# Weight decode of a fused attention and feed-forward block: first units inside block 0, row maxima at the head of a group, three units a group, eleven stashed tiles

## The chip, the cores and the metric

One Trainium2 chip, all eight of its cores. Each core does its own share and no core waits for another, so the time of a run is the device time of the slowest core, in microseconds (us). A core has TensorE (PE, with its weight loads shown as PEld), VectorE (DVE), ScalarE (ACT), GpSimd (POOL) and SyncE (SP, which here only starts transfers). Smaller is better.

## What is computed

One transformer block in float32, on 2048 tokens of width 1024:

```python
mod = (silu(c) @ wmod).reshape(1, 6, 1, -1)       # sa, ca, ga, sb, cb, gb; ga, gb clamped away from 0
h = layernorm(x) * (1 + ca) + sa
x = x + ga * attention(h, Wq, Wk, Wv, Wo)         # 32 heads of 32, 8 key/value heads, rope, causal
h = layernorm(x) * (1 + cb) + sb
Wg, Wu, Wd = (dequant4(codes, absmax).T ...)      # NF4[codes] * absmax of its block of 64
y1 = h @ Wg + h @ g_lora_a @ g_lora_b
y2 = h @ Wu + h @ u_lora_a @ u_lora_b
x3 = relu(y1) * y2                                # width 2752
x = x + gb * (x3 @ Wd + x3 @ d_lora_a @ d_lora_b)
```

The codes are int32, one of sixteen values each, and the sixteen levels are not evenly spaced.

## The kernel before

**Shares.** A core owns two tiles of 128 tokens, one early and one late. It computes keys and values for all 2048 tokens, in 8 blocks of 256, and queries, attention and the feed-forward for its own 256.

**Block stage** (`for b in range(NBLK)`, lines 717 to 757 on ACT, 952 to 971 on DVE). In block b, PE makes keys and values of block b and transposes the normalised tokens of block b+1; ACT copies each transposed piece to `h` with scale and shift (`modulate`, L643), and PE can be only two pieces ahead of it. Block 0 also makes the four queries. Beside this, 32 tiles of `wmod` are loaded (from ACT's queue, `reload_mods`, a ring of six), scaled by DVE or ACT, and summed by POOL.

**Attention** (8 groups, one key/value head each, of `NS` = 17 steps). In step s, PE makes transposed scores (`scores`, L1274 to L1280), ACT takes their exponential (L782), and PE multiplies by the values of step s-2 (`values`, L1296). `scores` of a step waits for the exponential of two steps before. The exponential's shift is the row maximum, an extra row of `qs`. So in the same steps PE also makes nine `score_block`s of the next group (in two PSUM buffers), DVE takes their maxima (`row_max`, L998 to L1013), PE transposes the eight columns of maxima (`turn_max`, step `TURN_AT`), DVE copies them to `mrow` (`copy_max`, L1020), ACT sends them by a DMA into row 96 of `qs` (`store_max`, step `MAX_OUT_AT`, L770), and step 0 of the next group waits until it has landed. DVE divides a finished group by its sums (`divide`, L1031 to L1046).

**Decode.** The 22 tiles of the feed-forward's width have three matrices each: 66 units of 128x1024. A unit costs ACT six passes in a row (`line`, L619; each waits for the one before), then DVE three (`decode`: L835, L838, L855), of which the last writes the weights. Units have four buffers. `load_unit(n)` on SP waits until unit n-4 has been decoded, stores it to HBM if it is one of the stashed, and loads codes and scales of unit n. ACT's first pass of unit n waits for these codes and for the decode of unit n-4. ACT is `LEAD` = 2 units ahead of DVE in the counting: `ahead` turns a stage's range of units into the same range plus two. The stages' shares are written out by hand: `UNITS_IN_BLOCK`, `UNITS_IN_GROUP`, `UNITS_BEFORE_X1`, and the rest is spread by a planner over the 22 feed-forward steps (`units_of_step`).

Before, ACT does units 0 and 1 ahead of block 0 (`lines(range(LEAD))`, L719), one unit in each block and two in each group, at fixed steps (`LINES_AT` = 4 and 11: six steps each, one pass in each). DVE decodes between the row maxima (`DECODE_AT`) and divides after the sixth (`DIVIDE_AT`). Tiles 0 to 7 (24 units) are stashed and read back in the feed-forward; the other 42 units are decoded straight into its rings, two of them ahead of it and 40 beside it.

**Feed-forward.** Step i: PE makes gate and up of tile FEED[i] (L1363, L1367) and, two steps later, its part of down (L1374, L1379). ACT takes the relu (L817), DVE the product (L1095). Both have decode passes of later units ahead of these in their order.

## Time and profile before

| | us |
|---|---|
| median of 3 runs (lowest to highest) | 972.16 (967.32 to 973.5) |
| the profiled execution, its own time | 968.73 |
| its span on the slowest core, core 3 | 966.9 |
| spans of the other seven cores | 939.5 to 956.1 |
| busy on core 3: PE, ACT, DVE, POOL | 820.9, 595.0, 527.1, 118.2 |

The profiler's records of core 3 are read. Its span runs from the first instruction to the last, 1.8 us less than the device time of that execution. A row of a timeline is: start, duration, engine, line of the kernel, operation, output and inputs with their shape, count, and in brackets the idle time of the engine just before and what ended it. "SPq" and "ACTq" are transfers being issued from a queue, not being carried.

### The profile page before, as it was taken

The numbers are of one execution on the slowest core, as the hardware profiler recorded it, in microseconds if no ns is written. First come the engines' busy times: TensorE is split into PE (matmuls) and PEld (weight loads), VectorE is DVE, ScalarE is ACT, GpSimd is POOL, SyncE is SP. The second block draws the span as 40 slices with busy tenths as digits, with TensorE's granted clock in tenths as the row PEclk, the third lists the DMA queues.
The fourth block names the chain that finished last, engine by engine and source line by source line (L and its number), as shares of the span: only waits on it lengthen the run. The fifth ranks groups of instructions, "written<-read, shape, count | busy, mean of one in ns | idle before, by whom it ended". The sixth has DMA issues, their size and how long they took to land.

```text
span 966.9 us, 8813 instructions; the slowest of 8 cores (939.5 to 966.9 us)
## 1 busy us (share of the span) xinstructions
PE 820.9 (85%) x3024; PEld 505.1 (52%) x3024; DVE 527.1 (55%) x770; ACT 595.0 (62%) x759; POOL 118.2 (12%) x103
## 2 busy tenths in 40 slices
PE   5571979887875699889899799977999999998997
PEld 3361868766754344335344253334666666565652
DVE  5421868888974338266474468364454544555412
ACT  1026417556823266375474557849999999999910
POOL 0000546666660000000000000000000000000000
PEclk9765999999995699799897899987999999999998
DMA  8987379999759963746637325347575766675301
GB/s 267 319 237 174 111 207 297 271 263 274 204 135 233 196 182 104 166 143 154 165 116 176 94 65 177 118 120 217 149 207 161 211 193 182 191 200 154 121 1 43
DMA packets 114525, 169.19 MB, mean 175 GB/s; under 512 B 56400, under 2 KB 79840, under 8 KB 113584
## 3 DMA queue, kind: packets, MB, share of 16 engines
q1 hardware_dynamic: 106576, 140.24, 54.5%
q10 hardware_dynamic: 7808, 28.35, 8.8%
q8 instruction: 24, 0.39, 0.2%
q14 instruction: 21, 0.17, 0.1%
q0 software_dynamic: 96, 0.04, 0.0%
HBM read 143.78 MB, written 24.77 MB: 174 GB/s over the span
## 4 chain that ended last, share of the span: by engine, by line
PE 37%; ACT 24%; DMA 14%; DVE 12%; issue 6%; SPq 4%; POOL 1%; ACTq 0%; DVEq 0%
ACT dec_sb L619 23%; PE ps L1296 9%; DMA wm_sb<-wmod_d 4%; DMA qs_sb<-mrow_sb 4%; PE ps L1363 4%; DMA xn_sb<-x_d 3%; PE ps L1274 3%; PE ps L1158 3%; PE ps L1324 3%; PE ps L1379 3%; PE ps L1247 2%; PE ps L1277 2%; PE ps L1186 2%; DMA cod_sb<-ucodes_d 2%; DVE ctx_t_sb L1046 1%
## 5 line engine op out<-in xcount | busy, mean ns | idle before, releaser
L619 ACT ACTIVATE dec_sb<-dec_sb,cuts_sb 128x1024 f32<-128x1024 f32 (+1 forms) x330 | 372.7, 1136 | 6.7
L1363 PE MATMUL ps<-h_sb,gu_ring_sb 128*128 128x256 f32 (+1 forms) x704 | 163.3, 385 | 2.9 <-ACT z_sb L809 2.9
L782 ACT ACTIVATE pt_sb<-ps 128x512 f32<-128x512 f32 x136 | 81.1, 597 | 134.6 <-PE ps L1274 55.8
L1363 PEld LDWEIGHTS ps<-h_sb,gu_ring_sb 128*128 128x128 f32 (+1 forms) x704 | 131.1, 189 | 38.7 <-issue 17.1
L590 POOL TENSOR_TENSOR wm_sb<-wm_sb 128x512 f32<-128x512 f32 x64 | 94.6, 1478 | 162.1 <-DVE wm_sb L870 157.3
L1296 PE MATMUL ps<-pt_sb,v_fix_sb 128*64 128x512 f32 x160 | 95.8, 686 | 0.0
L619 ACT ACTIVATE dec_sb<-cod_sb,cuts_sb 128x1024 f32<-128x1024 int32 (+1 forms) x66 | 74.2, 1127 | 29.7 <-DMA cod_sb<-ucodes_d 17.0
L835 DVE TENSOR_SCALAR cod_sb<-cod_sb 128x1024 f32<-128x1024 int32 (+1 forms) x66 | 46.0, 697 | 80.9 <-ACT dec_sb L619 80.6
L998 DVE TENSOR_REDUCE cand_sb<-ps 128x1 f32<-128x1024 f32 x32 | 39.1, 1221 | 93.4 <-PE ps L1241 93.2
L1379 PE MATMUL ps<-d_ring_sb,x_sb 128*128 128x512 f32 (+1 forms) x176 | 84.4, 623 | 0.0
L838 DVE SCALAR_TENSOR_TENSOR dec_sb<-cod_sb,dec_sb 128x1024 f32<-128x1024 f32 (+1 forms) x66 | 83.0, 1258 | 1.8
L1277 PE MATMUL ps<-qs_sb,ks_sb 97*128 97x512 f32 x80 | 49.4, 618 | 27.4 <-DMA qs_sb<-mrow_sb 27.4
L1186 PE MATMUL ps<-wkv_sb,h_sb 128*128 128x256 f32 x256 | 68.3, 410 | 0.8 <-ACT v_st_sb L668 0.8
L1171 PE MATMUL ps<-h_sb,wkv_sb 128*128 128x256 f32 x256 | 68.8, 412 | 0.0
L1146 PE MATMUL ps<-ident_sb,xn_sb 128*128 128x128 f32 x128 | 28.8, 317 | 40.3 <-ACT h_sb L643 40.1
L1000 DVE TENSOR_REDUCE var_max_sb<-ps 128x8 f32<-128x1024 f32 x32 | 39.1, 1223 | 38.0 <-PE ps L1247 38.0
L1095 DVE SCALAR_TENSOR_TENSOR x_sb<-relu_sb,ps 128x256 f32<-128x256 f32 (+1 forms) x22 | 9.2, 419 | 89.1 <-ACT relu_sb L817 89.1
L1296 PE MATMUL ps<-pt_sb,v_var_sb 128*128 128x512 f32 x112 | 57.2, 591 | 0.0
L1277 PEld LDWEIGHTS ps<-qs_sb,ks_sb 97*128 97x128 f32 x80 | 16.0, 200 | 78.1 <-issue 26.9
L1379 PEld LDWEIGHTS ps<-d_ring_sb,x_sb 128*128 128x128 f32 (+1 forms) x176 | 32.7, 196 | 43.2 <-issue 43.2
L1186 PEld LDWEIGHTS ps<-wkv_sb,h_sb 128*128 128x128 f32 x256 | 50.3, 207 | 7.6 <-ACT v_st_sb L668 0.9
L1171 PEld LDWEIGHTS ps<-h_sb,wkv_sb 128*128 128x128 f32 x256 | 50.3, 210 | 6.1
(132 smaller groups left out, 1005.2 us busy)
## 6 DMA issues: line engine op xcount, KB each, us to landing
wm_sb<-wmod_d ACTq DMA_DIRECT2D x42, 512.0 KB, 7.7
stash<-dec_sb SPq DMA_DIRECT2D x24, 512.0 KB, 3.0
scl_sb<-dscale_d SPq DMA_DIRECT2D x44, 256.0 KB, 5.7
cod_sb<-gcodes_d SPq DMA_DIRECT2D x21, 512.0 KB, 5.5
scl_sb<-gscale_d SPq DMA_DIRECT2D x42, 256.0 KB, 6.0
cod_sb<-ucodes_d SPq DMA_DIRECT2D x21, 512.0 KB, 4.5
scl_sb<-uscale_d SPq DMA_DIRECT2D x42, 256.0 KB, 5.7
cod_sb<-dcodes_d SPq DMA_DIRECT2D x21, 512.0 KB, 5.1
```

Source lines behind the costliest of these rows:

```text
L590: chain.link(pool.tensor_tensor(w[:, 0:n, :], w[:, 0:n, :], w[:, n:2 * n, :], ALU.add))
L619: ins = act.activation(dec[b][0:rows, 0:cols], source[0:rows, 0:cols], ACT.Prelu, scale=scale, bias=cuts[0:rows, i:i + 1], alpha=alpha)
L782: act.activation(pt[at % PT_RING][:], st_ps[at % 2], ACT.Exp, scale=SCALE).then_inc(p_ready, 1)
L835: dve.tensor_scalar(clamped, code, LEAST, MOST, ALU.max, ALU.min).then_inc(clamp_done, 1)
L838: STT(chained, clamped, CHAIN_ZERO, chained, ALU.add, ALU.subtract).then_inc(t_done, 1)
L998: ins = dve.reduce_max(cand[:, HPG + hh, LOW:LOW + 1], flat, AX_X)
L1171: last = pe.matmul(kq_ps[use % 2][:, part * OWN:(part + 1) * OWN], wkv[:, k, part * P:(part + 1) * P], h[b % 2][:, k, :], start=(k == 0), ...
L1186: last = pe.matmul(v_ps[:, t * DKV:(t + 1) * DKV], h[b % 2][:, k, t * P:(t + 1) * P], wkv[:, k, DKV:2 * DKV], start=(k == 0), stop=(k == K ...
L1277: last = pe.matmul(st_ps[at % 2], ks[b][:, j * P:(j + 1) * P], q[kind == "high"], start=True, stop=not diagonal)
L1296: pe.matmul(to, w, pt[at % PT_RING][:], start=(s < 2), stop=(s == NS - 1), skip_group_check=True).then_inc(p_used, 1)
L1363: last = pe.matmul(out, w[:, k * n:(k + 1) * n], h2[:, k, :], start=(k == 0), stop=False)
L1379: last = pe.matmul(y_ps[t][:, half, :], x3[i % 3][0:n, t * P:(t + 1) * P], d_ring[i % D_RING][0:n, half * HALF:(half + 1) * HALF], start=( ...
```

## The change

Six edits, all in the order of work; the arithmetic stays.

1. Eleven tiles are stashed (33 units). Blocks 1 to 7 decode one unit each and block 0 none (in DVE's counting); a group decodes three. So 31 units are done by the end of attention where it was 24; two more follow, and 33 stand beside the feed-forward where it was 40.
2. ACT's passes for units 0 and 1 move from ahead of block 0 into it: unit 0 between the modulations, unit 1 at its end.
3. Maxima in steps 0 to 8 of a group; `TURN_AT` 13 to 10, `MAX_OUT_AT` 15 to 12.
4. ACT's passes are spread over the 17 steps: 18 of them, so one a step and two in the last.
5. DVE takes all nine maxima, copies them, divides the group before, and then decodes its three units.
6. In the last group ACT does one unit in the steps and two behind them, and DVE divides it after its three decodes.

```diff
-STASHED = 8
+STASHED = 11
-UNITS_IN_BLOCK = (1,) * NBLK
-UNITS_IN_GROUP = (2,) * NKV
+UNITS_IN_BLOCK = (0,) + (1,) * (NBLK - 1)
+UNITS_IN_GROUP = (3,) * NKV
...
-MAX_AT = {s: j for j, s in enumerate((0, 1, 3, 4, 5, 7, 8, 9, 11))}
-TURN_AT = 13
+MAX_AT = {s: j for j, s in enumerate(range(9))}
+TURN_AT = 10
...
-MAX_OUT_AT = 15
+MAX_OUT_AT = 12
...
-DECODE_AT = {1: (0, 0), 2: (0, 1), 3: (0, 2), 6: (1, 0), 7: (1, 1), 8: (1, 2)}
-DIVIDE_AT = 5
-LINES_AT = (4, 11)
...
                 load_x(2)
-                lines(range(LEAD))
                 for b in range(NBLK):
-                    units = ahead(units_of_block, b)
+                    units = ahead(units_of_block, b) if b else range(LEAD)
...
                     units = ahead(units_of_group, g)
+                    if g == NKV - 1:
+                        units = units[:1]
+                    todo = [(n, i) for n in units for i in range(LINES)]
...
-                        for n, first in zip(units[:1] if g == NKV - 1 else units, LINES_AT):
-                            if first <= s < first + LINES:
-                                line(n, s - first)
-                lines(units[1:])
+                        for n, i in todo[len(todo) * s // NS:len(todo) * (s + 1) // NS]:
+                            line(n, i)
+                lines(ahead(units_of_group, NKV - 1)[1:])
...
                     if b < NBLK - 1:
-                        decoded(units[0:1])
+                        decoded(units)
...
                     if b == NBLK - 1:
 
-                        decoded(units[0:1])
+                        decoded(units)
...
-                    decoded(units[1:])
...
                     for j in range(NMAX):
                         if g + 1 < NKV:
                             row_max(g + 1, j)
-                        if j in DECODE_AT:
-                            decode(units[DECODE_AT[j][0]], DECODE_AT[j][1])
-                        if g and j == DIVIDE_AT:
-                            divide(g - 1)
                     if g + 1 < NKV:
                         copy_max(g + 1)
-                    else:
-                        divide(g)
+                    if g:
+                        divide(g - 1)
+                    decoded(units)
+                divide(NKV - 1)
```

## Rows read from the trace of the kernel before

**Rows 1.** Windows: length; PE, PEld, DVE, ACT, POOL busy; clock; DMA share; GB/s.
```profile
62.00:92.20 30.20, 5.51 (x23) 4.26 (x22) 4.49 (x9) 13.16 (x15) 0.00 (x0) 0.61 0.92 218
...
134.80:315.50 180.70, 141.95 (x640) 116.32 (x639) 139.57 (x218) 100.71 (x185) 96.36 (x81) 0.86 0.87 238
315.50:357.10 41.60, 31.16 (x104) 16.11 (x103) 16.93 (x19) 21.97 (x29) 0.00 (x0) 0.82 0.80 187
357.10:590.10 233.00, 206.33 (x642) 96.18 (x642) 134.85 (x202) 131.96 (x174) 0.00 (x0) 0.90 0.52 134
590.10:616.20 26.10, 26.05 (x70) 9.83 (x70) 10.18 (x18) 17.56 (x25) 0.00 (x0) 1.00 0.46 139
...
668.20:892.00 223.80, 217.12 (x799) 143.17 (x800) 109.05 (x120) 215.40 (x203) 0.00 (x0) 0.99 0.67 185
```

**Rows 2.** Timeline, ACT and then PE, blocks 0 and 1.
```profile
80.17 1.15 ACT L619 ACTIVATE dec_sb<-cod_sb,cuts_sb 128x1024 f32<-128x1024 int32 x1 [17.04 <-DMA cod_sb<-ucodes_d]
...
142.09 2.44 ACT L688 ACTIVATE wm_sb<-wm_sb,silu_c_sb 128x128 f32<-128x128 f32 x8 [6.84 <-DMA wm_sb<-wmod_d]
...
92.21 0.69 PE L1146 MATMUL ps<-ident_sb,xn_sb 128*128 128x128 f32 x2 [24.70 <-ACT h_sb L643]
```

**Rows 3.** Timeline, PE: step 0 of two groups, step 9 of the last.
```profile
471.69 0.50 PE L1277 MATMUL ps<-qs_sb,ks_sb 97*128 97x512 f32 x1 [2.43 <-DMA qs_sb<-mrow_sb]
...
590.12 0.50 PE L1277 MATMUL ps<-qs_sb,ks_sb 97*128 97x512 f32 x1 [2.02 <-DMA qs_sb<-mrow_sb]
...
602.91 0.80 PE L1277 MATMUL ps<-qs_sb,ks_sb 97*128 97x512 f32 x1
```

**Rows 4.** Timeline, PE: two score blocks, each with the values matmul behind it.
```profile
443.53 0.63 PE L1241 MATMUL ps<-ks_sb,qs_sb 96*128 96x512 f32 x2
444.09 1.07 PE L1296 MATMUL ps<-pt_sb,v_fix_sb 128*64 128x512 f32 x2
...
445.65 0.22 PE L1243 MATMUL ps<-ks_sb,qs_sb 96*128 96x128 f32 x1
...
446.66 1.02 PE L1296 MATMUL ps<-pt_sb,v_var_sb 128*128 128x512 f32 x2
```

**Rows 5.** Timeline, DVE: a divide and what follows it, a decode.
```profile
453.46 0.71 DVE L1031 STREAM_TRANSPOSE turned_sb<-ps 128x512 f32<-128x512 f32 x1
...
458.60 1.23 DVE L998 TENSOR_REDUCE cand_sb<-ps 128x1 f32<-128x1024 f32 x1
...
598.48 0.69 DVE L835 TENSOR_SCALAR cod_sb<-cod_sb 128x1024 f32<-128x1024 int32 x1
...
600.54 1.23 DVE L855 TENSOR_TENSOR dec_sb<-dec_sb,scl_sb 128x1024 f32<-128x1024 f32 x1
```

**Rows 6.** Timeline, SP: the codes of a unit are asked for.
```profile
449.62 0.43 SPq L390 DMA_DIRECT2D cod_sb<-gcodes_d  x1
```

**Rows 7.** DMA view of the attention stage: issues, KB each, median us to landing.
```profile
cod_sb<-dcodes_d SPq DMA_DIRECT2D x5, 512.0 KB, 4.9
```

**Rows 8.** Timeline, ACT: two exponentials with one decode pass between them.
```profile
463.85 0.59 ACT L782 ACTIVATE pt_sb<-ps 128x512 f32<-128x512 f32 x1
...
465.37 0.59 ACT L782 ACTIVATE pt_sb<-ps 128x512 f32<-128x512 f32 x1
```

**Rows 9.** Windows, PE only: busy, granted clock, DMA share, behind a wait for `mrow`.
```profile
396.00:400.00 4.00, 4.00 (x12) 0.50 0.99 193
...
404.00:408.00 4.00, 4.00 (x10) 0.84 0.49 78
```

**Rows 10.** Chain that ended last, feed-forward: start us, us, what.
```profile
897.83 3.45 PE ps L1363 x16
...
906.72 3.63 PE ps L1379 x8
910.35 3.45 PE ps L1363 x16
```

**Rows 11.** Waits in 316 to 357 us, group 0: who, for whom, us in total, times, longest.
```profile
PE ps L1241 <- DMA qs_sb<-qh_scratch: 8.3, 1, 8.3
```

## The prediction

> **What bounds the kernel now.** I read the windows by stage first, then the timeline at the edges of the stages, then one group of attention step by step, and last the chain of waits in the feed-forward.
>
> The windows show four regimes [rows 1]. In 62.0 to 92.2 us PE is busy 5.5 us of 30.2 while the DMA engines are at 0.92. The reader is to see why in the timeline: ACT waits 17.04 us for the codes of unit 1, has finished the passes of units 0 and 1 only at 91.6, and PE has then idled 24.70 us for ACT's `h` [rows 2]. From 134.8 to 315.5 the DMA share is 0.87. In attention (357.1 to 590.1) PE is busy 206 us of 233, ACT 132 and DVE 135, so PE's order with its waits is the bound: each group begins with a wait for `mrow`, 2.43 and 2.02 us in the two shown [rows 3]. In 668.2 to 892 both PE (217 of 223.8) and ACT (215) are full [rows 1].
>
> **Feed-forward.** A full step of PE costs 910.35 - 897.83 = 12.52 us where ACT is no longer in its way, 3.63 of it down [rows 10]. 897.83 begins gate and up of step 18. From 668.2 to there PE made 18 gate-and-ups and 16 downs: 16 x 12.52 + 2 x 8.89 = 218.1 us, and took 229.6. So ACT costs PE only 11.5 us there, though seven units of decode fewer are 7 x 6 x 1.136 = 48 us less ACT work. ACT's load falls to 1.5 units a step, 10.2 us and a relu, under 12.52. The planner puts three units ahead of step 0, and ACT then does relu 0 some 7 us later than now; PE needs its product only in step 2, 17 us in. I take -11.5, between -8 and -13. The nine more stash loads replace seven units' codes and scales at a DMA share of 0.67 [rows 1], hidden.
>
> **Block 0 and the blocks.** The 24.70 us of PE go. What is late next: ACT's square root of block 2 needs x, measured only some 3 us after ACT would ask (I charge 2); the loads of `wq` were asked for at 62 us and the queries would want them from 80. So the queries end about 23 us earlier. Then comes what the move adds: unit 1's six passes, 6 x 1.136 = 6.8 us, stand at the end of block 0 on ACT behind the wait for `wm` (6.84 us) and its scaling [rows 2], and ahead of the modulation of block 2. PE can run only two pieces ahead of ACT, so it waits them out in full: 23 - 6.8 = 16. Block 1 carries one unit less of codes and stash, 1.5 MB at 238 GB/s = 6 us of a stage in which the DMA is 0.87 busy; that gives something back, from 0 to 6, and I take 2. Sum -18. Bounds: -24 (all of the PE wait) and -10 (the DMA-bound blocks hand part of it back: SP's and ACT's loads come earlier into a queue that was full until 92 us).
>
> **A group of attention.** Call the start of its step 0 zero. PE alone first. The last group has no score blocks: step 9 begins 602.91 - 590.12 = 12.8 us in [rows 3]; it takes 26.1 [rows 1], and less the last two steps' values (2 x 0.9) a step 17 would begin at 24.3. Steps 9 and 10 are 1.2 each, the later ones 1.44. A high block adds 0.56, a variable one 1.01 [rows 4], the diagonal one about 0.9 (estimate, eight small matmuls): 4 x 0.56 + 4 x 1.01 + 0.9 = 7.2. So PE needs 31.5 us; groups 1 to 6 take (590.12 - 357.1) / 6 = 38.8 now. The rest is the wait for `mrow`, PE at 1.2 GHz behind it (granted 0.50, next 0.84 eleven us later [rows 9]) and a wait for DVE in the diagonal block.
>
> Maxima at the head: block 8 is done at 12.8 + 7.2 = 20.0. DVE ends it, adds and reduces by 21.1; PE turns at the end of step 10, 22.4; the copy, small, ends at 22.9. ACT sends at step 12, about 25, and with the 4.7 to 6.9 us that these transfers took it lands by 32, before or about when PE is through. The wait for `mrow` goes.
>
> What is late next is the third unit. The ring has four buffers, so ACT's first pass of it, at step 12, waits for the codes that SP may ask for only when DVE has decoded the group's first unit. Before, that decode sat among the maxima. Now DVE does it behind all nine maxima, the copy and the divide:
>
> - copy done 22.9
> - divide, 453.46 to about 458.55, 5.1 us [rows 5]: 28.0
> - decode of the first unit, 598.48 to 601.77, 3.3 us [rows 5]: 31.3
> - SP stores the old unit and asks for the codes 0.4 us later (449.62 against DVE's end at 449.2 [rows 6]); landing 4.9 us [rows 7], 4.1 in the quietest group: 36.0 to 36.6.
>
> ACT is at that pass at about 25. It waits 11 us, and works in order, as the 24.70 us of rows 2 show (the modulations stood behind a pass that waited): exponentials 13 to 16 are held. PE gets through step 14 and then idles from 28 to 38. After landing ACT needs a pass, exponential 13, a pass, 14, a pass, 15, at 1.52 us a pair [rows 8]: 36.3 + 3 x 1.52 = 40.9, and scores of the next step 0 wait for exponential 15. PE at full clock: 41. But PE resumes behind 10 us of idleness at 1.2 GHz; steps 15 and 16 then take 2.3 to 2.8 us each instead of 1.44, which gives 42.5, and the first steps of the next group another 1 to 2. I take 44.0 us a group, bounds 41.0 (no clock loss) and 47.5 (slow for as long as in [rows 9]). DVE is free at 37.9, so it holds nobody.
>
> Groups 1 to 6: 6 x (44.0 - 38.8) = +31. Group 0 took 41.6 [rows 1], behind 8.3 of waiting for the next group's keys [rows 11]; after it is 8.3 + 44.0 less the divide it has not, 5.1, = 47.2: +6. Group 7 has one unit in its steps and stays at 26. Sum +37, bounds +16 and +61. The ends come from the clock term alone; the chain without it is already 2 us longer than a group now.
>
> **The stage between.** In group 7 the divide waits for a decode whose last pass is in step 16: done 3.3 + 5.1 us after it. PE makes seven of eight products of the first half meanwhile, 6.1 us, so +1.3. ACT has four units instead of three between the last exponential and the second modulation, 27 us in a gap of 34: hidden. I take +1.5.
>
> **Sum:** -18 + 37 + 1.5 - 11.5 = +9 on the profiled execution's 968.7 = 977.7. The median of the runs is 3.4 above that execution, and core 3, whose groups are slowest now (its clock falls most often), has most to lose of what a common chain makes equal; the two pull opposite ways and I leave 978.
>
> Two rules of the Trainium skill speak to this. "Perfetto Trace Analysis" (Optimization Strategy) says that a kernel with several regimes may gain by interleaving them, which is what moving decode out of the ACT-full feed-forward into attention does; rows 1 bear out that ACT is idle there 101 us of 233, and by the rule alone this is the first rival below. "TensorE: Matmul & The Clock Gate" (HAM oscillation) says that a loop which waits once per tile starts every tile at the low clock; rows 9 show it behind one wait, while the last group, behind 2.02 us of waiting, has a clock of 1.00 [rows 1, 3], and by the rule this is the second rival.
>
> **The rivals.**
>
> *The ring does not bind.* If the codes come by step 12, or ACT's wait is short, a group is bound by PE's 31.5 us plus some 3 of small waits: 34.5, so 7 x -4.5 = -32 in attention and 968.7 - 18 - 32 + 1.5 - 11.5 = 909. For it: ACT's work is only 17 x 1.52 + 1 = 27 us and DVE's 25 a group. Against it: the order of DVE above, which nothing relaxes. Between it and my forecast lies the chain at full clock, 41.0 a group: 968.7 - 18 + 16 + 1.5 - 11.5 = 957.
>
> *The clock stays low through the head.* If each idle of 10 us leaves PE at 1.2 GHz for 8 us or more of the head, block 8 comes 3.5 us later and the whole chain with it: 47.5 a group, 978 + 7 x 3.5 = 1002. It decides from about 4 us of low clock in the head. For it: 396 to 408 in rows 9. Against it: part of the slow time falls on steps 15 and 16, where ACT is slower than PE anyway.
>
> *Block 0 gives nothing.* The blocks are DMA-bound and the start only moves into the queue: -18 becomes -5, 991.
>
> **How the numbers follow.** Forecast (42.5 to 46 a group) 0.47, 967 to 992. Ring does not bind 0.08, 909. Chain at full clock 0.17, 957. Low clock through the head 0.18, 1002. Block 0 gives nothing 0.10, 991. A range of 948 to 1004 leaves out the ring rival and the outer parts of the two ends, some 2 in 10. Against a median of 972.2, one per cent is 9.7 us, about what can be told from no change. Faster by over 1% (under 962.4): 0.08 + 0.13 + 0.02 = 0.23. Slower by over 1% (above 981.9): 0.18 + 0.09 + 0.14 = 0.41. Within: 0.36.
>
> **What the profile after would show.** PE's 24.7 us wait near 67 us gone, and a PE wait of 10 to 12 us near 115. ACT in each group 0 to 6 waiting about 11 us at L619 for `cod_sb`, PE idle 8 to 10 us behind it at step 15, and a granted clock of 0.5 there; no wait for `mrow`; groups of 41 to 47 us. Feed-forward at 12.5 us a step from its start. The forecast is wrong if ACT's waits for codes in attention sum to less than 40 us, if groups are under 40 us, or if attention begins less than 10 us earlier than now.

## The result, and the profile after

The changed kernel takes 996.99 us (median of 4 runs, 991.28 to 1000.33) against 970.68 (967.32 to 973.5) for the kernel before, timed beside it: a ratio of 1.029, with a 95% interval of 1.0226 to 1.0353. So it is some 26 us slower. Ratios, here and below, leave out executions in which one die ran for longer at a lower clock than the other. The forecast was 978.0 in a range of 948 to 1004, with "slower" as the likeliest of the three outcomes. The profiled execution took 1000.33 us, 998.5 of it the span of core 6; the slowest core before was core 3. The view of the cores gives span and mean granted clock of each; core 5 is the fastest:

```profile
core 3: 990.5 us, clock 0.891
...
core 5: 964.3 us, clock 0.901
core 6: 998.5 us, clock 0.868
```

The forecast was made for core 3, so the stages are compared there first. The windows of core 3 after (length; PE, PEld, DVE, ACT, POOL busy; clock; DMA share; GB/s) are the stretch from the end of the queries to attention, then groups 0 to 6 of attention, then the feed-forward to the start of its last matmul:

```profile
113.80:301.80 188.00, 138.78 (x643) 114.01 (x641) 136.68 (x218) 107.41 (x191) 90.75 (x81) 0.86 0.81 220
301.80:624.00 322.20, 237.72 (x746) 110.67 (x745) 177.58 (x240) 196.91 (x245) 0.00 (x0) 0.82 0.62 152
703.10:983.60 280.50, 280.50 (x1020) 179.01 (x1020) 105.67 (x123) 198.91 (x197) 0.00 (x0) 0.99 0.57 154
```

The middle line tells most of it. Before, groups 0 to 6 took 41.6 + 233.0 = 274.6 us with PE busy for 31.16 + 206.33 = 237.5 [rows 1]. After, they take 322.2 us with PE busy for 237.7. PE's work is the same to 0.2 us, and the rest of the growth, some 47 us, is idle time. In the last line PE is busy for 280.5 us of 280.5: the feed-forward has become free of ACT, as wanted.

| Core 3, us | before | after | measured | forecast |
|---|---|---|---|---|
| start of attention | 315.5 | 301.8 | -13.7 | -18 |
| attention, from its first scores to its last | 297.9 | 344.8 | +46.9 | +37 |
| the stage between | 54.8 | 56.5 | +1.7 | +1.5 |
| feed-forward | 292.1 | 280.5 | -11.6 | -11.5 |
| sum | | | +23.3 | +9 |

Core 6 took 8.0 us more than core 3. So the forecast's 977.7 for the profiled execution is short by 9.9 in attention, 4.3 ahead of it and 8 for the core: 1000.

Which wait is it? Three of the six costliest waits of core 6 in the page (who and for whom; total, times, longest) belong to attention, and they name one link three times over:

```profile
ACT dec_sb L616 <- DMA cod_sb<-dcodes_d: 97.8, 8, 13.8
PE ps L1272 <- ACT pt_sb L781: 80.1, 7, 13.1
DVE cand_sb L995 <- PE ps L1236: 92.7, 29, 17.2
```

ACT waits for codes, PE waits for ACT's exponentials, DVE waits for PE's next scores. No engine is short of speed; they stand in a ring. One group of core 6, which starts at 402.16, shows the ring in its timeline (start, duration, what, and in brackets the idle time before it and what ended it), first PE, then DVE, SP and ACT:

```profile
402.16 0.49 PE L1272 MATMUL ps<-qs_sb,ks_sb 97*128 97x512 f32 x1
...
424.18 0.27 PE L1255 MATMUL ps<-ident_sb,nm_sb 128*8 128x128 f32 x1
...
428.92 1.07 PE L1291 MATMUL ps<-pt_sb,v_fix_sb 128*64 128x512 f32 x2
443.10 0.79 PE L1272 MATMUL ps<-qs_sb,ks_sb 97*128 97x512 f32 x1 [13.11 <-ACT pt_sb L781]
...
448.80 0.68 PE L1272 MATMUL ps<-qs_sb,ks_sb 97*128 97x512 f32 x1
...
424.49 0.28 DVE L1017 CAST mrow_sb<-ps 8x128 fp32r<-8x128 f32 x1 [1.91 <-PE ps L1255]
424.98 0.72 DVE L1028 STREAM_TRANSPOSE turned_sb<-ps 128x512 f32<-128x512 f32 x1 [0.22 <-DVE mrow_sb L1017]
...
430.12 0.69 DVE L833 TENSOR_SCALAR cod_sb<-cod_sb 128x1024 f32<-128x1024 int32 x1
...
432.18 1.23 DVE L853 TENSOR_TENSOR dec_sb<-dec_sb,scl_sb 128x1024 f32<-128x1024 f32 x1
...
433.81 0.43 SPq L387 DMA_DIRECT2D cod_sb<-dcodes_d  x1
...
436.99 0.43 SPq L387 DMA_DIRECT2D cod_sb<-gcodes_d  x1
...
440.19 0.51 SPq L387 DMA_DIRECT2D cod_sb<-ucodes_d  x1
...
426.99 0.60 ACT L781 ACTIVATE pt_sb<-ps 128x512 f32<-128x512 f32 x1
441.41 1.15 ACT L616 ACTIVATE dec_sb<-cod_sb,cuts_sb 128x1024 f32<-128x1024 int32 x1 [13.82 <-DMA cod_sb<-dcodes_d]
```

Read it from the bottom up. ACT is through its exponential at 427.6 and stands until 441.4 for the codes of the group's third unit. SP asked for them only at 433.81, because their buffer was free only when DVE had ended the group's first decode at 433.4. That decode began at 430.12, behind the divide of 424.98 to 430.1, which stood behind the copy at 424.49, which stood behind all nine maxima. PE has its last values done at 430.0 and resumes at 443.10. Measured from the group's start, against the offsets of the forecast:

| Link | forecast | measured |
|---|---|---|
| turn | 22.4 | 22.0 |
| copy ended | 22.9 | 22.6 |
| divide ended | 28.0 | 27.9 |
| decode ended | 31.3 | 31.3 |
| codes asked for | 31.7 | 31.7 |
| codes there, ACT resumes | 36.3 | 39.3 |
| next group starts | 44.0 | 46.6 |

Each link up to the request came within 0.4 us. The landing is the link that the forecast had too short: it took 7.6 us here. How long it takes differs by core. In the DMA view (issues, KB each, median us from issue to landing) core 3 has 6.5 us in 330 to 631 us:

```profile
cod_sb<-dcodes_d SPq DMA_DIRECT2D x7, 512.0 KB, 6.5
```

Core 6 has 6.8, and the other six cores 4.2 to 5.2. Core 0 has 4.9, the figure of core 3 before [rows 7], and its groups are as much shorter. For that a view of one DVE line serves well, the copy L1017, which comes once a group (durations min/median/max, first and last start). From 310 us on, core 3's are seven, six periods between the first and the last:

```profile
L1017 DVE CAST mrow_sb<-ps x7: 278/279/279, 332.8 to 601.5; 8x128 fp32r<-8x128 f32 x7
```

(601.5 - 332.8) / 6 = 44.8 us a period; core 0's (585.0 - 325.7) / 6 = 43.2; the mean of the eight cores is 43.5. The kernel before had 38.9 on core 3 but 35.1 on core 1, and 36.6 in the mean. So the change costs every core between 4.8 and 8.3 us a group, 6.9 in the mean. I call this "the period" below; it is the one number that goes through all the experiments. (The copy of group 0 comes late, so in the changed kernel this way of counting is a little short: from the start of group 1 to that of group 7 it is 45.4 us a group on core 3 and 44.3 in the mean, where the kernel before has 36.7.)

The granted clock behind the hole, in windows of PE alone (length, busy, clock, DMA share, GB/s), core 6:

```profile
426.00:430.00 4.00, 3.99 (x9) 1.00 0.01 1
...
434.00:438.00 4.00, 0.00 (x0) 0.50 0.87 210
...
446.00:450.00 4.00, 4.00 (x14) 0.60 1.06 320
450.00:454.00 4.00, 4.00 (x15) 1.00 1.06 238
```

PE is at 1.00 (2.4 GHz) before the hole, at 0.50 (1.2 GHz) in it and for some 6 us behind it, and back at 1.00 from 450 on, 1 us into the next group. So most of the slow clock falls on steps 15 and 16, and the head of this group is not slowed. It holds for nearly all: over the first 8 us of groups 1 to 7 the mean granted clock was 0.97 or more in 50 of the 56 cases (seven groups, eight cores) and 0.80 or 0.81 in six. The DMA share shows the other half of the ring: 0.01 in 426 to 430, while ACT already waits for codes that nobody may ask for, and 1.06 behind the hole.

### The profile page after: what moved, and what is told of

The parts are those of the page before. It is cut to its first block, busy times and chain, and to the rows that moved or that the text cites. A ratio compares the mean times of both kernels' runs of the same rounds, so it can differ in the third digit from the quotient of the medians.

```text
span 998.5 us, 8830 instructions; the slowest of 8 cores (964.3 to 998.5 us)
## 1 busy us (share of the span) xinstructions
PE 827.7 (83%) x3024; PEld 511.0 (51%) x3024; DVE 524.3 (53%) x770; ACT 592.3 (59%) x759; POOL 110.1 (11%) x103
## 4 chain that ended last, share of the span: by engine, by line
PE 64%; DMA 14%; DVE 11%; ACT 4%; SPq 4%; issue 2%; ACTq 0%; DVEq 0%
PE ps L1358 16%; PE ps L1291 11%; PE ps L1374 8%; DMA xn_sb<-x_d 5%; DMA cod_sb<-dcodes_d 5%; DMA wm_sb<-wmod_d 4%; PE ps L1153 3%; PE ps L1181 3%; PE ps L1269 3%; PE ps L1362 3%; PE ps L1242 3%; PE ps L1272 2%; ACT dec_sb L616 2%; PE ps L1319 2%; PE ps L1166 2%
## 5 line engine op out<-in xcount | busy, mean ns | idle before, releaser
L616 ACT ACTIVATE dec_sb<-cod_sb,cuts_sb 128x1024 f32<-128x1024 int32 (+1 forms) x66 | 74.2, 1128 | 97.8 <-DMA cod_sb<-dcodes_d 97.8
L1272 PE MATMUL ps<-qs_sb,ks_sb 97*128 97x512 f32 x80 | 49.9, 624 | 86.5 <-ACT pt_sb L781 80.1
L587 POOL TENSOR_TENSOR wm_sb<-wm_sb 128x512 f32<-128x512 f32 x64 | 88.9, 1389 | 162.4 <-DVE wm_sb L868 153.3
L995 DVE TENSOR_REDUCE cand_sb<-ps 128x1 f32<-128x1024 f32 x32 | 39.2, 1224 | 92.7 <-PE ps L1236 92.7
L1374 PE MATMUL ps<-d_ring_sb,x_sb 128*128 128x512 f32 (+1 forms) x176 | 81.4, 605 | 0.0
L1181 PE MATMUL ps<-wkv_sb,h_sb 128*128 128x256 f32 x256 | 76.1, 445 | 0.8 <-ACT v_st_sb L665 0.8
L1166 PE MATMUL ps<-h_sb,wkv_sb 128*128 128x256 f32 x256 | 72.6, 429 | 0.0
L1181 PEld LDWEIGHTS ps<-wkv_sb,h_sb 128*128 128x128 f32 x256 | 55.4, 228 | 9.0 <-ACT v_st_sb L665 1.0
L997 DVE TENSOR_REDUCE var_max_sb<-ps 128x8 f32<-128x1024 f32 x32 | 39.2, 1225 | 38.9 <-PE ps L1242 38.9
L1166 PEld LDWEIGHTS ps<-h_sb,wkv_sb 128*128 128x128 f32 x256 | 52.5, 219 | 6.7
L1269 PE MATMUL ps<-qs_sb,ks_sb 97*128 97x512 f32 x112 | 50.8, 535 | 0.0
```

Source lines behind the costliest of these rows:

```text
L587: chain.link(pool.tensor_tensor(w[:, 0:n, :], w[:, 0:n, :], w[:, n:2 * n, :], ALU.add))
L616: ins = act.activation(dec[b][0:rows, 0:cols], source[0:rows, 0:cols], ACT.Prelu, scale=scale, bias=cuts[0:rows, i:i + 1], alpha=alpha)
L1166: last = pe.matmul(kq_ps[use % 2][:, part * OWN:(part + 1) * OWN], wkv[:, k, part * P:(part + 1) * P], h[b % 2][:, k, :], start=(k == 0), ...
L1181: last = pe.matmul(v_ps[:, t * DKV:(t + 1) * DKV], h[b % 2][:, k, t * P:(t + 1) * P], wkv[:, k, DKV:2 * DKV], start=(k == 0), stop=(k == K ...
L1269: last = pe.matmul(st_ps[at % 2], ks[b][:, first:first + P], q[t], start=(t == 0), stop=(t == 1))
L1272: last = pe.matmul(st_ps[at % 2], ks[b][:, j * P:(j + 1) * P], q[kind == "high"], start=True, stop=not diagonal)
```

## The experiments

The theory (the ring): the ring of four buffers ties ACT's first pass of the third unit to DVE's decode of the first; the price is the length of that chain. A rival (the load): three units a group are too much work for ACT, DVE or the DMA, and the wait for codes is only where it shows. Another (blocks or clock): the time is lost in the block stage or to the granted clock as such. Ratios are against the kernel before on the same chip.

The period in the table is that of the slowest core of the profiled execution, whose number stands behind it.

| Run | Ratio (95% interval) | Period, us (core) |
|---|---|---|
| before | 1 | 38.9 (3), mean 36.6 |
| changed, again | 1.022 (1.0152 to 1.0288) | 44.6 (2), mean 43.7 |
| ring of five | 0.961 (0.9565 to 0.9655) | 36.4 (6) |
| first unit decoded early | 0.9607 (0.9564 to 0.9649) | 36.4 (1) |
| decoded before the divide | 0.9828 (0.9757 to 0.99) | 40.8 (5), mean 39.2 |
| block part alone | 0.9888 (0.9834 to 0.9941) | 38.6 (5), mean 37.1 |
| maxima at the head alone | 0.9777 (0.9709 to 0.9845) | 35.5 (0), mean 35.0 |
| changed without the block part | 1.0352 (1.0283 to 1.0421) | 44.2 (5), mean 43.6 |
| early and spread | 0.9561 (0.9504 to 0.9617) | 36.4 (0) |
| five, early and spread | 0.961 (0.957 to 0.9649) | 36.4 (3) |
| the same, `wq` ahead | 0.9685 (0.9639 to 0.9731) | 36.6 (1) |
| two units among the maxima | 0.9184 (0.9138 to 0.9231) | 30.9 (4), mean 30.9 |
| one unit among the maxima | 0.9412 (0.936 to 0.9463) | 34.8 (6) |

**Two cuts through the link.** The ring of five leaves every order as it is and gives ACT one more buffer:

```diff
-UNIT_BUFS = 4
+UNIT_BUFS = 5
```

> The changed kernel with five unit buffers instead of four; nothing else. Ring theory: ACT's first pass of the third unit waits for codes that can only be asked for once the group's first unit is decoded; with a fifth buffer it hangs on the third unit of the group before. Then ACT's waits for codes in attention fall from 98 us (8 of them) to under 10, a group goes from about 45 to 35 or 36 us, and the time from 997 to about 932 (7 x 9.3 less). Rival (the third unit is simply too much work or traffic for a group, or the low clock is): groups stay above 42 us and the time above 980.

The first unit decoded early leaves the ring and moves one decode of DVE, from behind maxima, copy and divide to ahead of them:

```diff
+                    decoded(units[:1])
                     for j in range(NMAX):
...
                         divide(g - 1)
-                    decoded(units)
+                    decoded(units[1:])
```

> The changed kernel, but DVE decodes the group's first unit ahead of the nine maxima instead of behind maxima, copy and divide; four buffers as before. Ring theory: the same cure by another way, since the codes are asked for some 28 us earlier: groups of 35 to 37 us, 930 to 940 in all. Rival (the head of the group is what DVE must have free): PE waits 3 us a group for the first maximum and the time falls by less than 20 us.

Both came to 940 us, 0.961 of before, and to the same period of 36.4 us. The waits of the ring of five, core 6:

```profile
ACT dec_sb L616 <- DMA cod_sb<-gcodes_d: 19.9, 6, 4.7
PE ps L1236 <- DVE cand_sb L995: 13.9, 5, 3.0
```

The 97.8 us of ACT's waits have become 19.9 (under 10 were expected), and PE's wait for ACT is gone from the head of the list. The work is the same in both kernels and in the changed one, so the load rival falls: three units fit into a group. It does not follow that the codes are all there is, as the second line shows, to which I come below.

**A dose.** Here the decode of the first unit goes only past the divide, by 5.1 us of the chain:

```diff
                         copy_max(g + 1)
+                    decoded(units[:1])
                     if g:
                         divide(g - 1)
-                    decoded(units)
+                    decoded(units[1:])
```

> The changed kernel, but DVE decodes the group's first unit between the copy of the maxima and the divide, so the codes of the third unit are asked for one divide, 5.1 us, earlier; all else as changed. Ring theory (the wait is one serial chain, priced link by link): ACT's waits fall from 12 to 7 us, groups 1 to 6 get 5 us shorter, some 30 to 35 us less than the changed kernel. Rival (a threshold: PE's idleness and its low clock are what costs, and these stay while any wait is left): under 15 us less.

On the same chip the changed kernel was run once more:

> The changed kernel itself, once more, as the base on this chip for the three beside it. Every theory: 2.9% over the kernel before, between 1.02 and 1.04.

The changed kernel's ratio repeated, 1.022 beside 1.029, and so did its period. With the decode ahead of the divide the ratio is 0.9828, and ACT's waits, in the views of waits of the two kernels, go from

```profile
ACT dec_sb L616 <- DMA cod_sb<-dcodes_d: 99.4, 8, 20.9
```

to

```profile
ACT dec_sb L616 <- DMA cod_sb<-dcodes_d: 66.6, 8, 14.4
```

That is 32.8 us less. Group 0 has no divide, so the chain was shortened in six groups, by 6 x 5.1 = 31 us. From start to start, groups 1 to 6 are 44.4 us in the mean of the cores with the changed kernel and 39.2 with this one: 5.2 a group, one for one. The time fell by more, 1.022 - 0.9828 = 0.039 of 970 us, 38 us; attention also began 3.7 us earlier in the mean, though nothing ahead of it was changed, and the rest is within the two intervals. The ring is confirmed in size as well as in sign. The same pair goes against the blocks as the cause: nothing of the blocks was touched.

**The parts alone.** The block part on the kernel before (the diff is that of the change cut to the blocks):

```diff
-UNITS_IN_BLOCK = (1,) * NBLK
+UNITS_IN_BLOCK = (0,) + (1,) * (NBLK - 1)
...
-                lines(range(LEAD))
                 for b in range(NBLK):
-                    units = ahead(units_of_block, b)
+                    units = ahead(units_of_block, b) if b else range(LEAD)
...
```

> The kernel before with the block part alone: units 0 and 1 decoded inside block 0, one unit less in the blocks. My theory: attention begins 14 to 18 us earlier (24.7 us of PE wait gone, 7 of it back at unit 1's passes, 2 to 4 at the square root), one unit more stands beside the feed-forward, where it costs 0 to 7: time 12 lower, 955 to 965. Rival (the blocks are bound by DMA): attention begins less than 5 us earlier and the time stays within 4 of 971.

Attention begins at 301.1 us in the mean of the cores, 10.4 earlier than before's 311.5, where 14 to 18 were expected; the time falls by 1.1%, 11 us. PE's timeline on core 5 shows where the rest went, in the third use of the queries and at the start of block 1:

```profile
101.37 9.09 PE L1156 MATMUL ps<-h_sb,wq_sb 128*128 128x256 f32 x32 [5.32 <-DMA wq_sb<-wq_d]
...
133.21 0.69 PE L1144 MATMUL ps<-ident_sb,xn_sb 128*128 128x128 f32 x2 [10.19 <-ACT h_sb L643]
```

The second wait is unit 1's passes, which were in the forecast's sum (before, this wait is 5.2 us on core 3). The first is not: with some 24 us less idle time in front, PE overtakes the loads of `wq` on five of the eight cores, by 1.2 to 5.3 us.

The other part that stands alone is the order of the maxima, on the kernel before with its two units a group:

```diff
-MAX_AT = {s: j for j, s in enumerate((0, 1, 3, 4, 5, 7, 8, 9, 11))}
-TURN_AT = 13
+MAX_AT = {s: j for j, s in enumerate(range(9))}
+TURN_AT = 10
...
-MAX_OUT_AT = 15
+MAX_OUT_AT = 12
```

> The kernel before with the maxima alone moved to steps 0 to 8, turn at 10 and store at 12; two units a group, decoded among the maxima as before. My theory: the wait for mrow (2 to 5 us a group) and the low clock behind it go, groups fall from 38.8 to 33 to 35 us, time 30 lower, about 940. Rival (PE in the head is then bound by DVE, which has maxima and decodes there): DVE's maxima trail and groups stay at 37 or more, time above 960.

It gains 2.2%, 22 us, where 30 were expected. PE's waits in it:

```profile
PE ps L1252 <- DVE cand_sb L998: 12.9, 6, 2.1
PE ps L1277 <- DMA qs_sb<-mrow_sb: 7.5, 3, 6.9
```

The wait for `mrow` that opened each group [rows 3] is gone: the 7.5 us left are nearly all one wait of 6.9, the first. What stays is 2 us a group for DVE's maxima, the likeliest place of the missing 8 us; no run took it away alone. The 30 us were also worked out from the 38.8 us of the slowest core: in the mean of the cores the period fell only from 36.6 to 35.0. And the change without its block part:

```diff
-UNITS_IN_BLOCK = (0,) + (1,) * (NBLK - 1)
+UNITS_IN_BLOCK = (1,) * NBLK
...
+                lines(range(LEAD))
                 for b in range(NBLK):
-                    units = ahead(units_of_block, b) if b else range(LEAD)
+                    units = ahead(units_of_block, b)
```

> The changed kernel without its block part: units 0 and 1 ahead of block 0, one unit in each of the eight blocks, so one unit more is done by the end of attention. My theory: attention begins 10 to 13 us later than in the changed kernel and the groups stay at 44 to 46: 8 to 13 us above the changed kernel. Rival (what the blocks save is lost on the way to the end of attention): within 3 us of it.

It is slower than the changed kernel on the same chip by 1.0352 - 1.022 = 0.013, 13 us, with the same waits for codes in attention (92.4 us in 8). So the block part is a gain of 11 to 13 us, with the rest of the change or without it. The three runs divide the change: the blocks give 0.989, the maxima at the head 0.978, and the third unit, in the order in which the change puts it, costs 1.0352 / 0.9777 = 1.059, some 56 us, the feed-forward's gain of 11.6 already taken off. By the intervals of the two ratios that is uncertain by some 10 us.

**Repairing what is left.** Early and spread takes the early decode and distributes unit 1's six passes, in pairs behind three of the query copies, instead of all at the end of block 0:

```diff
                     for use in uses_of_block[b][1:]:
                         copy_kq(use)
+                        if b == 0 and use in (1, 2, 3):
+                            for i in (2 * use - 2, 2 * use - 1):
+                                line(units[1], i)
...
-                    lines(units[1:])
...
```

> The first unit ahead of the maxima, as in the run that did so, and besides unit 1's six passes by twos behind the copies of three queries in block 0, where ACT waits for PE, instead of in a row ahead of block 1. My theory: the PE wait of about 10 us at the start of block 1 shrinks to about 5, attention begins 5 to 7 us earlier than there, time 934 where that one had 940. Rival (DMA-bound blocks give it back): within 2 us of it.

The ratio is 0.9561, beside 0.9607 with the early decode alone; their intervals overlap. What shows the gain is the stage: the wait at the start of block 1 is back to what it was before, and attention begins at 290.6 in the mean, 9 us ahead of the run with the early decode alone:

```profile
122.06 0.69 PE L1144 MATMUL ps<-ident_sb,xn_sb 128*128 128x128 f32 x2 [5.20 <-ACT h_sb L640]
```

So I put all three repairs together, and added to the ring of five the early decode and the spread passes:

> The changed kernel with all three cures: five unit buffers, the first unit ahead of the maxima, unit 1's passes spread over the queries. Of the four-buffer version of this, ACT still waited 2 to 5 us a group for the codes of the next group's first unit. Ring theory: these last waits go too, groups fall from 36 or 37 to 34 or 35 us, time 5 to 15 under the four-buffer version's 0.956 of the kernel before: 0.94 to 0.95. Rival (PE and DVE bound the group by now): within 3 us of it.

This missed. No wait of ACT for codes is left in attention, yet the time is not better than without the fifth buffer (0.961 beside 0.9561), and the period of the slowest core is 36.4 us with all repairs as with any one. Two places explain it. The timeline of core 3, of PE in block 0, and of DVE and then PE at the start of a group:

```profile
106.04 9.89 PE L1156 MATMUL ps<-h_sb,wq_sb 128*128 128x256 f32 x32 [10.62 <-DMA wq_sb<-wq_d]
...
420.75 1.23 DVE L855 TENSOR_TENSOR dec_sb<-dec_sb,scl_sb 128x1024 f32<-128x1024 f32 x1
422.01 1.23 DVE L997 TENSOR_REDUCE cand_sb<-ps 128x1 f32<-128x1024 f32 x1
...
423.29 1.22 PE L1239 MATMUL ps<-ks_sb,qs_sb 96*128 96x512 f32 x2 [2.72 <-DVE cand_sb L997]
```

and the windows of PE alone around it:

```profile
418.00:422.00 4.00, 2.57 (x9) 1.00 0.81 128
422.00:426.00 4.00, 2.71 (x4) 0.53 1.02 338
426.00:430.00 4.00, 4.00 (x10) 0.50 1.07 234
430.00:434.00 4.00, 4.00 (x10) 0.69 1.06 217
434.00:438.00 4.00, 4.00 (x17) 1.00 1.07 150
```

Two decodes at the end of a group and the early one of the next stand in a row on DVE. They end at 421.98, and the next group began at 415.21: they run 6.8 us into it, and its maxima stand behind them. PE waits 2.72 us for the first maximum, and then works for about 9 us at 1.2 GHz. So 2.7 us of waiting cost 5.5 of period, if the 30.9 us below are what a group takes without it. The Trainium skill, "TensorE: Matmul & The Clock Gate" (HAM oscillation), describes a loop that waits for a load once per tile and so starts every tile at the low clock; the windows agree, with 0.53, 0.50 and 0.69 from 422 to 434 us, around and behind a wait that is here one for DVE. The fifth unit's load in block 0 goes ahead of `wq` on the same queue, and PE waits 10.62 us there; on the eight cores the longest such wait is 2.8 to 10.6 us, and attention begins 8.7 us later in the mean than without the fifth buffer. The order of these loads could be tried by itself, with those of the units put behind the two `wq` tiles:

```diff
                 for b in range(NBLK):
-                    for n in range(sent, ...):
-                        load_unit(n)
-                        sent = n + 1
                     if b == 0:
                         for k in range(WQ_RING, WQ_RING + 2):
                             load_wq(k)
+                    for n in range(sent, ...):
+                        load_unit(n)
+                        sent = n + 1
```

> The run beside it, and SP asks for units 2 to 4 in block 0 behind the fifth and sixth tile of Wq instead of ahead of them. My theory: on the cores where PE waited 3 to 4 us for Wq in the queries (1, 2 and 3 in the changed kernel) that wait goes and the queries end 2 to 4 us earlier there; the slowest core gains 0 to 4 us. Rival (the later unit loads fall into the DMA-bound blocks): nothing, or 1 to 3 us slower.

This missed too, at 0.9685. The wait moved to a later tile of `wq` and grew, to between 8.8 and 14.7 us on the eight cores. On core 1:

```profile
115.77 9.53 PE L1156 MATMUL ps<-h_sb,wq_sb 128*128 128x256 f32 x32 [13.41 <-DMA wq_sb<-wq_d]
```

The last two tiles are asked for behind the units' loads in any case. A fifth buffer buys nothing in attention once DVE decodes early, and it costs in block 0.

**DVE's order as the cause of both waits.** If DVE is late with the maxima because decodes are heaped ahead of them, and late with the buffers because decodes are heaped behind them, then decodes belong among them, where the DVE of the changed kernel stands idle: in the group of core 6 above, eight waits for PE's scores, of 0.6 to 1.4 us, add up to 8.0 us between its first maximum and its last. (Most of the 92.7 us of DVE's wait in the page is not this, but 8 to 11 us at the end of each group, behind the hole.) Four buffers, unit 1's passes spread, two of the three units in single steps between the maxima, the third behind the divide:

```diff
+DECODE_AT = {1: (0, 0), 2: (0, 1), 3: (0, 2), 5: (1, 0), 6: (1, 1), 7: (1, 2)}
...
                             row_max(g + 1, j)
+                        if j in DECODE_AT:
+                            decode(units[DECODE_AT[j][0]], DECODE_AT[j][1])
...
-                    decoded(units)
+                    decoded(units[2:])
```

> The changed kernel with unit 1's passes spread over the queries, and with the first two units of a group decoded operation by operation among the maxima (behind maxima 1, 2, 3 and 5, 6, 7), only the third behind the divide; four buffers. My theory now: the versions with the first unit ahead of the maxima are bound by DVE, whose decodes end 3 us into the next group; PE waits 2.7 us for the maximum of block 0 and runs at the low clock behind it. With DVE's gaps in the head filled, the decodes end before the next group starts: PE's wait for DVE under 1 us, groups from 36.5 to 33 or 34 us, time 0.93 to 0.94 of the kernel before. Rival (a decode among the maxima holds up the score blocks, as DVE did in the kernel before): groups stay at 36 or more and the time at 0.95 to 0.96.

894.67 us, 0.9184 of before, a greater gain than the 0.93 to 0.94 that I expected. One stretch of attention on core 4 (windows, columns as above), and its copy once a group:

```profile
330.00:550.00 220.00, 219.75 (x736) 101.20 (x735) 167.88 (x242) 195.02 (x250) 0.00 (x0) 1.00 0.82 217
```

```profile
L1021 DVE CAST mrow_sb<-ps x7: 278/279/279, 330.9 to 516.3; 8x128 fp32r<-8x128 f32 x7
```

PE is busy for 219.75 us of 220 and its granted clock is 1.00 throughout. The period is (516.3 - 330.9) / 6 = 30.9 us, on every core 30.9 or 31.0, beside the 31.5 that the prediction worked out for PE alone. The control puts only the first unit among the maxima:

```diff
+DECODE_AT = {2: (0, 0), 4: (0, 1), 6: (0, 2)}
...
-                    decoded(units)
+                    decoded(units[1:])
```

> As the run beside it, but only the group's first unit among the maxima (behind 2, 4 and 6) and two behind the divide. My theory: DVE ends some 1 us before the next group, so PE does not wait for it, but the codes of the next group's first unit come 2 to 5 us late as in the four-buffer version: ACT waits 10 to 20 us in six waits, and the time is 5 to 12 us above the run beside it. Rival (that wait is covered by ACT's slack): within 3 us.

918.05 us, 23 more than with two units there, where 5 to 12 were expected: right in direction, too small in size. The waits, core 6:

```profile
ACT dec_sb L618 <- DMA cod_sb<-gcodes_d: 22.9, 6, 6.5
...
PE ps L1275 <- ACT pt_sb L785: 10.5, 6, 3.3
```

The second unit's buffer is now the late one, PE waits for it by way of ACT, 10.5 us in six groups, and the period is 3.9 us longer than with two units among the maxima, more than twice the wait of 1.75 a group.

## Why the prediction came out as it did

**The chain in a group: right.** The waits, their place and their order came as forecast: ACT at the first pass of the third unit, PE behind it at step 15, the clock at 0.50 there, no wait for `mrow`. The four runs that cut or shorten the link (ring of five, early, before the divide, two among) each took away most of what the theory says, or more. From start to start, groups 1 to 6 took 44.3 us in the mean of the eight cores, beside a forecast of 44.0.

**Its size on core 3: too small by 9.9 us.** +46.9 against +37. The term that was mis-sized is the landing of the codes. It was taken at 4.9 us, from five loads of one kind on core 3 before [rows 7]; the same view has 6.6 for the gate codes and 4.2 for the up codes. On core 3 it was now 6.5. That is 1.6 a group and accounts for the period (core 3's groups 1 to 6, start to start, took 45.4 against 44.0: 6 x 1.4 = 8.4 us). Group 0 took 49.5 us instead of 47.2, 2.3 more; group 7 took 0.4 less; rounding in the +37 is the rest.

Why the landing is longer on cores 3 and 6 stays open. One cause suggests itself: the loads of the next two units, asked for 3.2 us apart behind it, share the DMA engines with it. The run with the decode before the divide speaks against it. There the second load is asked for 8.3 us behind the first, and the first still has medians of 4.2 to 7.0 us by core, where the changed kernel has 4.2 to 6.8; on its core 5:

```profile
cod_sb<-dcodes_d SPq DMA_DIRECT2D x8, 512.0 KB, 7.0
```

**The blocks: too large by 4.3 us.** -13.7 on core 3, -12.6 in the mean over the cores, against -18 (bounds -24 to -10). The queries did end 19.7 us earlier in the mean, where 23 was forecast, and unit 1's passes gave back what was charged. The step that failed is the loads of `wq`. I had written that they were asked for at 62 us and wanted from 80, and charged nothing. But only four of the eight tiles are asked for at 62; the next two wait until PE has done with the first, and SP of core 3 asked for them at 85.33 us. PE of core 3 in the queries:

```profile
96.84 9.61 PE L1153 MATMUL ps<-h_sb,wq_sb 128*128 128x256 f32 x32 [4.30 <-DMA wq_sb<-wq_d]
```

Four cores have such a wait, of 1 to 4.3 us. On core 6 there is none; there it is ACT's root, which was charged at 2 us and waited 6.83, with PE idle for 4.45 us behind it:

```profile
74.70 0.20 ACT L632 ACTIVATE work_sb<-work_sb 128x2 f32<-128x2 f32 x1 [6.83 <-DVE work_sb L885]
```

**The stage between and the feed-forward: right**, +1.7 against +1.5 and -11.6 against -11.5. In the second some luck helps: about 1 us of it is the last eight matmuls, behind all the steps, which had a granted clock of 0.76 before and 1.00 after. The bound by PE's own step of 12.52 us [rows 10], rather than by the work taken from ACT, is what made the latter small and near.

**Which core is slowest: wrong.** The sum ended by saying that core 3 had most to lose of what a common chain makes equal. In the copies, the spread of the periods did shrink, from 35.1 to 38.9 before to 42.2 to 45.0 after, but each core came out longer, core 3 stayed near the top, and the maximum went to core 6: 8 us more than core 3 in span. 4.9 of these it had already at the start of attention (306.7 against 301.8): 1.2 at the end of the queries, the rest in the blocks, where its granted clock was 0.76 and core 3's 0.86. Its stretches of 0.81, told below, lie in just this time and are the likely cause, but no run took them away alone, and in the repeated run core 2 began attention at 308.2 without any; the rest are attention (346.8 against 344.8) and feed-forward (281.8 against 280.5).

**The rivals.** "The ring does not bind" (909) was refuted for this kernel, and 894.67 us with DVE reordered (and unit 1's passes spread) shows that its price was, if anything, too small: take the link away and attention is PE-bound. (Its sum has a slip: 38.8 less 34.5 is 4.3 a group, not 4.5, which gives 911.) "Chain at full clock" (957) is refuted by the period. "The clock stays low through the head" (1002) has nearly the measured time and the wrong mechanism: core 6 is back at 1.00 from 450 us on, while the group starts at 448.80, and 50 of the 56 heads of groups had 0.97 or more. The granted clock as such, apart from the wait, is no cause either: the repeated run lost the same with no stretch of 0.81 on any core. "Block 0 gives nothing" (991) is refuted by the two block runs, 11 to 13 us. So the time alone would have pointed to the wrong one of them. And the sign of the forecast was no strong claim: it put "slower" at 0.41 and "within one per cent" at 0.36, with its own number in the latter.

What the forecast did not look for is the cheap way out. It found that nothing relaxes DVE's order, and took that order as given.

## What to carry to other kernels

In a ring of buffers that is filled in one engine's order and emptied in another's, look for the slot whose release stands behind the longest run of other work, and put that release where its engine is idle; a further buffer only hides it, and costs load time elsewhere. Price a wait as the whole loop from release to use, with the landing taken as a range over the cores, since the slowest core sets the time, and with the low clock behind it: here a wait of 2.7 us a group was 5.5 of period, and with nearly every wait gone a group was 30.9 us long, in the mean of the cores, instead of 43.5. When the work of an engine is unchanged and its stage grows, as here with 237.5 and 237.7 us, the first question is not "which engine is too slow" but "which order".

## What the hardware showed that was not expected

**A granted clock of 0.81 under full load, on some cores of a die.** In the queries, 98 to 106 us, PE was busy without a gap on cores 6 and 4 (windows of PE alone):

```profile
98.00:106.00 8.00, 8.00 (x33) 0.81 0.93 228
```

```profile
98.00:106.00 8.00, 7.99 (x40) 1.00 0.76 226
```

The first is core 6, the second core 4, of the same die. 33 matmuls against 40 are 0.83, so the clock is time lost: in the timeline a use of the queries, 32 matmuls, takes core 6 8.67 us and core 4 7.15. Core 7 was at 0.81 like core 6. Both were so in four stretches between 86 and 248 us, 141 and 145 us in all; in every other profile here there is no such stretch on any core. In the other runs of the changed kernel it was other cores whose mean clock was the lowest, so it belongs to the run, not to the core. The Trainium skill, "TensorE: Matmul & The Clock Gate" (Part 1: The HAM clock gate), says that the whole die goes to 13/16 of its clock once three of its cores run dense matmuls; the figure agrees, the whole die does not: cores 4 and 5 kept 1.00 in these 8 us.

**Both dies can hold 1.00.** With PE busy for 219.75 of 220 us, core 4 of the kernel with two units among the maxima was granted 1.00 throughout. So were all eight cores from 340 to 520 us, each with PE busy for 179.3 us or more of 180, and they had a mean clock of 0.931 to 0.941 over the span, beside 0.868 to 0.901 in the changed kernel. The busier kernel had the higher clock.

**A load of 512 KB lands in 4.2 us or in 7.6,** with the same queue and the same kernel: medians of 4.2 on core 2, 4.9 on core 0 and 6.5 on core 3, and 7.6 in the group shown of core 6. The second and third units' codes of a group, each asked for 3.2 us behind the last, take longer each time: 7.2 and 9.4 us on core 0, 9.2 and 11.7 on core 3.
